# Last FFN token chunk 512 wide with its norms in place by groups, and the last head's projection pieces placed earlier

## What was changed

The FFN's last 512 tokens become one chunk (`k` = 3) of 512-wide tiles for row blocks 0 to 23; blocks 24 to 31 are computed 256 wide, first the first half of the tokens, then the second half (`k` = 4). So there are 264 late tiles for 288. The items of FFN chunks 0 and 1 are taken at one to a tile from tile 193 on (two at every eighth tile below 224), those of chunk 2 at one to a tile beside them. The last two norms, one for each half of 256 tokens, are done in place by groups of 4, 7, 7, 7 and 7 row blocks: of the first half three groups on VectorE between the last six tiles and two on GpSimd, of the second half all five on VectorE; SyncE issues their stores, behind its loads. In slot 31, eight of the 16 projection pieces are placed in the first five of its 20 steps and eight in the other fifteen, where they were spread evenly; the first half's loads of the attention output stand with the ninth piece, as before.

```diff
-N_TILE = 288
+N_TILE = 264
...
-            for x in pieces[i * len(pieces) // n:(i + 1) * len(pieces) // n]:
+            if s == NH - 1:
+                some = pieces[8 * i // 5:8 * (i + 1) // 5] if i < 5 else pieces[
+                    8 + 8 * (i - 5) // 15:8 + 8 * (i - 4) // 15]
+            else:
+                some = pieces[i * len(pieces) // n:(i + 1) * len(pieces) // n]
+            for x in some:
...
-        + [("f", k, w) for w in range(32) for k in (0, 1)] + [("f", k, w) for k in (2, 3, 4) for w in range(32)])
-def tokens(stage, k):
-    return (k * 512, 512) if stage == "w" or k < 3 else (768 + k * 256, 256)
+        + [("f", k, w) for w in range(32) for k in (0, 1)] + [("f", 2, w) for w in range(32)]
+        + [("f", 3, w) for w in range(32)] + [("f", 4, w) for w in range(24, 32)])
+def tokens(stage, k, w=0):
+    if stage == "f" and k >= 3 and w >= 24:
+        return 768 + k * 256, 256
+    return k * 512, 512
+GROUPS = [(0, 4), (4, 11), (11, 18), (18, 25), (25, 32)]
+N_BY_V = (3, 5)
...
 def norm_items():
-    queue, out = [], []
+    queue, kept, out = [], [], []
     for u in range(N_TILE):
-        n = 1 if u < 192 and u % 8 or 224 <= u < 256 else 2
-        out.append(queue[:n] if len(queue) else [])
-        queue = queue[n:]
-        for m, at in enumerate(SUMS_AT):
+        n = 2 if u < 224 and u % 8 == 0 else 1
+        out.append(kept[:1] + queue[:n])
+        kept, queue = kept[1:], queue[n:]
+        for m, at in enumerate(SUMS_AT[:7]):
             if at == u:
-                queue += [(m, w) for w in range(32)]
-    queue += [(8, w) for w in range(32)]
-    return out + [queue]
+                (kept if m == 6 else queue).extend((m, w) for w in range(32))
+    assert not queue + kept
+    return out
 ITEMS = norm_items()
 ITEM_NO = {x: i for i, x in enumerate(x for y in ITEMS for x in y)}
+N_ITEM = len(ITEM_NO)
+LOADS = [x for y in ITEMS for x in y if x[0] < 6]
+LOAD_NO = {x: i for i, x in enumerate(LOADS)}
...
+    def last_blocks(w0, w1, half):
+        y, w = (YX, w0) if w1 <= 4 else (YF, w0 - 4)
+        return y[:, w * 512:(w + w1 - w0) * 512].rearrange("p (w s) -> p w s", w=w1 - w0)[
+            :, :, half * 256:half * 256 + 256]
     def sum_of(u):
         stage, k, w = LATE[u]
         if u < 192:
             return XA[u % 3][:]
         if k == 2:
             return YF[:, w * 512:w * 512 + 512]
-        if k == 4:
-            return YF[:, 6144 + w * 256:6400 + w * 256]
-        return YX[:, w * 256:w * 256 + 256] if w < 8 else YF[:, (w - 8) * 256:(w - 7) * 256]
+        y = YX[:, w * 512:w * 512 + 512] if w < 4 else YF[:, (w - 4) * 512:(w - 3) * 512]
+        return y[:, columns(u)]
...
-            if (stage, k) == ("f", 3) and w >= 8:
-                v.wait_ge(v_ny, ITEM_NO[6, (w - 8) // 2] + 1)
-            if (stage, k) == ("f", 4):
-                v.wait_ge(v_ny, ITEM_NO[6, 12 + w // 2] + 1)
+            if (stage, k) == ("f", 3) and w >= 4:
+                v.wait_ge(v_ny, ITEM_NO[6, w - 4] + 1)
...
+        def last_group(half, i):
+            m = 7 + half
+            y = last_blocks(*GROUPS[i], half)
+            shape = [128, GROUPS[i][1] - GROUPS[i][0], 256]
+            cols = norm_columns(m)
+            if i == 0:
+                v.wait_ge(v_mv, 4 * m + 4)
+                v.wait_ge(v_acs, LAST_OF[m] + 1)
+                v.wait_ge(a_sq, LAST_OF[m] + 1)
+            v.tensor_tensor(y, y, MEAN[1][:, cols].unsqueeze(1).broadcast_to(shape),
                             op=ALU.subtract).then_inc(v_sub, 1)
-            if w == 0:
-                v.wait_ge(a_r, 9)
-            v.wait_ge(v_sub, ITEM_NO[8, 0] + w // 8 + 1)
-            v.tensor_tensor(y, y, RSTD[0][:, 0:256].unsqueeze(1).broadcast_to([128, 8, 256]),
-                            op=ALU.mult).then_inc(v_ny, 1)
+            if i == 0:
+                v.wait_ge(a_r, m + 1)
+            v.wait_ge(v_sub, N_ITEM + half * N_BY_V[0] + i + 1)
+            v.tensor_tensor(y, y, RSTD[1][:, cols].unsqueeze(1).broadcast_to(shape), op=ALU.mult).then_inc(v_grp, 1)
...
+            if u >= N_TILE - 6 and (u - N_TILE + 6) % 2 == 0:
+                last_group(0, (u - N_TILE + 6) // 2)
         add_squares(N_TILE - 1)
         moments(8)
-        for w in range(0, 32, 8):
-            last_items(w)
+        for i in range(N_BY_V[1]):
+            last_group(1, i)
...
+        for half in range(2):
+            for i, (w0, w1) in enumerate(GROUPS):
+                if i < N_BY_V[half]:
+                    y.wait_ge(v_grp, half * N_BY_V[0] + i + 1)
+                else:
+                    y.wait_ge(g_grp, half * (5 - N_BY_V[0]) + i - N_BY_V[half] + 1)
+                y.dma_start(out=o_out[w0:w1, :, 1536 + half * 256:1792 + half * 256].rearrange("w p s -> p w s"),
+                            in_=last_blocks(w0, w1, half)).then_inc(l_out, 16)
...
+        def last_group(half, i):
+            m = 7 + half
+            w0, w1 = GROUPS[i]
+            cols = norm_columns(m)
+            g.wait_ge(v_mv, 4 * m + 4)
+            g.wait_ge(v_acs, LAST_OF[m] + 1)
+            g.wait_ge(a_sq, LAST_OF[m] + 1)
+            y, shape = last_blocks(w0, w1, half), [128, w1 - w0, 256]
+            g.tensor_tensor(y, y, MEAN[1][:, cols].unsqueeze(1).broadcast_to(shape), op=ALU.subtract).then_inc(g_sub, 1)
+            g.wait_ge(a_r, m + 1)
+            g.wait_ge(g_sub, half * (5 - N_BY_V[0]) + i - N_BY_V[half] + 1)
+            g.tensor_tensor(y, y, RSTD[1][:, cols].unsqueeze(1).broadcast_to(shape), op=ALU.mult).then_inc(g_grp, 1)
         for u in range(N_TILE):
             if u < 192:
                 tile_store(u)
             for m, w in ITEMS[u]:
                 item_store(ITEM_NO[m, w], m, w)
-        for w in range(0, 32, 8):
-            last_store(w)
+        for half in range(2):
+            for i in range(N_BY_V[half], 5):
+                last_group(half, i)
```

More of the change, by code:

```diff
@@ L237, in build_nc @@
     v_acs, v_acq, t_stat, v_mv, a_r = sem("v_acs"), sem("v_acq"), sem("t_stat"), sem("v_mv"), sem("a_r")
+    v_grp, g_grp, g_sub = sem("v_grp"), sem("g_grp"), sem("g_sub")
     a_ln, v_sub, v_ny, a_y1 = sem("a_ln"), sem("v_sub"), sem("v_ny"), sem("a_y1")
@@ L294, in build_nc, with rows @@
     HALF = [XT[:, p * IC * 1024:(p + 1) * IC * 1024] for p in range(2)]
-    def rows(k, c, stage="w"):
-        t0, nt = tokens(stage, k)
+    def rows(k, c, stage="w", w=0):
+        t0, nt = tokens(stage, k, w)
         c0 = c * 1024 + t0 % 1024
@@ L331, in strip_landed, with norm_acc, norm_columns, columns @@
             eng.wait_ge(l_sg[n % 4], 16 * (n // 4 - 15))
+    def norm_acc(m):
+        return 1 if m == 8 else NORMS[m][1] % 2
+    def norm_columns(m):
+        return slice((m - 7) * 256, (m - 6) * 256) if m >= 7 else slice(0, 512)
     def width(u):
-        return tokens(*LATE[u][:2])[1]
+        return tokens(*LATE[u])[1]
+    def columns(u):
+        t0, nt = tokens(*LATE[u])
+        return slice(t0 % 512, t0 % 512 + nt)
+    def last_blocks(w0, w1, half):
+        y, w = (YX, w0) if w1 <= 4 else (YF, w0 - 4)
+        return y[:, w * 512:(w + w1 - w0) * 512].rearrange("p (w s) -> p w s", w=w1 - w0)[
+            :, :, half * 256:half * 256 + 256]
     def sum_of(u):
@@ L483, in late @@
                         t.wait_ge(g_att, NG - 3 + k)
-                mm = t.matmul(LATE_BANKS[u % 6][:, 0:width(u)], strip(n)[:, c * 128:(c + 1) * 128], rows(k, c, stage),
+                mm = t.matmul(LATE_BANKS[u % 6][:, 0:width(u)], strip(n)[:, c * 128:(c + 1) * 128], rows(k, c, stage, w),
                               start=(c == 0), stop=(c == IC - 1))
@@ L489, in sums @@
         def sums(m):
-            k = NORMS[m][1] % 2
+            k = norm_acc(m)
             t.wait_ge(v_acs, LAST_OF[m] + 1)
@@ L497, in sums @@
                 t.wait_ge(v_mv, 4 * m)
-            n = tokens(*NORMS[m])[1]
-            t.matmul(PV[0][:, 0:n], ONE32[:], ACS[k][:, 0:n], start=True, stop=True)
-            t.matmul(PV[1][:, 0:n], ONE32[:], ACQ[k][:, 0:n], start=True, stop=True).then_inc(t_stat, 1)
+            cols = norm_columns(m)
+            n = cols.stop - cols.start
+            t.matmul(PV[0][:, 0:n], ONE32[:], ACS[k][:, cols], start=True, stop=True)
+            t.matmul(PV[1][:, 0:n], ONE32[:], ACQ[k][:, cols], start=True, stop=True).then_inc(t_stat, 1)
         for x in STEPS:
@@ L648, in add_squares @@
         def add_squares(u):
-            k, w, nt = LATE[u][1] % 2, LATE[u][2], width(u)
+            k, w = LATE[u][1] % 2 if u < N_TILE - 8 else 1, LATE[u][2]
+            acq, sq = ACQ[k][:, columns(u)], SQ[u % 2][:, 0:width(u)]
             v.wait_ge(a_sq, u + 1)
@@ L653, in add_squares @@
                     v.wait_ge(t_stat, norm_before(u) + 1)
-                v.tensor_copy(ACQ[k][:, 0:nt], SQ[u % 2][:, 0:nt]).then_inc(v_acq, 1)
+                v.tensor_copy(acq, sq).then_inc(v_acq, 1)
             else:
                 v.wait_ge(v_acq, u)
```

(76 more changed lines are left out.)

## What the kernel has to compute

```python
def attention(x, wq, wk, wv, wo):          # 32 heads of 128, 8 key/value heads, causal, rotary
    ...
    return out @ wo.T

def ffn(input, weight, scale_param):
    row_scale = jnp.clip(jnp.mean(jnp.abs(weight), axis=1), 1e-08, None)
    binary_weight = jnp.sign(weight / row_scale[:, None])
    out = jnp.einsum('bsi,oi->bso', input, binary_weight)
    out = out * row_scale[None, None, :] * scale_param[None, None, :]
    return jnp.nan_to_num(out, nan=0.0, posinf=1000000.0, neginf=-1000000.0)

x = layernorm(x + attention(x, wq, wk, wv, wo))    # x: (8, 2048, 4096), no weights in the norm
x = layernorm(x + ffn(x, weight, scale_param))
```

## Where the time went without the edit

| what | value |
|---|---|
| median of three runs | 3861.13 us |
| the profiled execution's own time | 3855.35 us |
| its span in the trace (slowest core) | 3853.8 us |
| TensorE matmuls busy | 3680.7 us (96%) |
| VectorE busy | 2445.5 us (63%) |
| ScalarE busy | 1198.7 us (31%) |
| GpSimd busy | 670.8 us (17%) |
| granted TensorE clock, mean of a core | 0.982 to 0.984 |

### Its profile

One profiled execution on the slowest core, in us unless ns is written; L12 is line 12 of the kernel. 1 busy time (PEld: TensorE's weight loads), 2 busy tenths in 40 slices (PEclk: granted clock), 3 DMA queues, 4 the chain that ended last, 5 costly groups with the idle time before them and its releaser, 6 DMA issues.

```text
span 3853.8 us, 59949 instructions; the slowest of 8 cores (3838.6 to 3853.8 us)
## 1 busy us (share of the span) xinstructions
PE 3680.7 (96%) x18340; PEld 1787.0 (46%) x18340; DVE 2445.5 (63%) x3600; ACT 1198.7 (31%) x1859; POOL 670.8 (17%) x1070
## 2 busy tenths in 40 slices
PE   4899999999999999999979999999999999999896
PEld 1344444444444444444434444444444444444785
DVE  0377887878878788786873333345445656577876
ACT  0045445554454545545550000111111111100110
POOL 4012221221222212221220000111111111111120
PEclk8899999999999999999999999999999999999998
DMA  9744544444443534443274444588996667588875
GB/s 150 118 86 81 99 80 88 82 90 91 89 91 70 96 74 89 79 80 72 56 228 159 153 152 153 175 229 239 235 222 171 200 196 205 157 261 257 251 228 167
DMA packets 198632, 558.67 MB, mean 145 GB/s; under 512 B 25136, under 2 KB 52272, under 8 KB 183088
## 3 DMA queue, kind: packets, MB, share of 16 engines
q0 software_dynamic: 65952, 251.73, 30.2%
q1 hardware_dynamic: 132368, 303.11, 28.3%
HBM read 538.53 MB, written 184.03 MB: 187 GB/s over the span
## 4 chain that ended last, share of the span: by engine, by line
PE 83%; DMA 6%; DVE 5%; issue 3%; ACT 1%; SPq 1%; another core or an unknown queue 1%; POOL 0%; DVEq 0%; ACTq 0%; POOLq 0%
PE pj L387 31%; PE sr L484 25%; PE pj L484 12%; PE sr L413 6%; PE pv L431 5%; DMA out<-ny 3%; DMA xtb<-xt 1%; PE sr L376 1%; SPq L850 1%; DVE tf L623 1%; PE pj L376 1%; DVE yfb L694 1%; DMA xl<-yf_scr 1%; PE sr L440 1%
## 5 line engine op out<-in xcount | busy, mean ns | idle before, releaser
L387 PE MATMUL pj<-xtb,ws 128*128 128x512 bf16 x5760 | 1347.6, 380 | 3.6 <-DVE qt L551 3.4
L387 PEld LDWEIGHTS pj<-xtb,ws 128*128 128x128 bf16 x5760 | 559.7, 98 | 651.6 <-issue 12.3
L484 PE MATMUL sr<-xtb,sgb 128*128 128x512 bf16 (+1 forms) x3456 | 605.1, 337 | 5.9 <-DMA sgb<-sgn_scr 5.7
L484 PE MATMUL sr<-xtb,ws 128*128 128x512 bf16 x2688 | 585.2, 380 | 0.0
L753 ACT ACTIVATE pb<-sr 128x1024 bf16<-128x1024 f32 x384 | 389.2, 1020 | 292.3 <-PE sr L413 161.6
L484 PEld LDWEIGHTS sr<-xtb,sgb 128*128 128x128 fp8e4 x3456 | 339.5, 98 | 269.2 <-issue 10.3
L573 DVE TENSOR_TENSOR acc<-acc,pb 128x512 f32<-128x512 f32 (+1 forms) x512 | 337.5, 659 | 118.7 <-ACT pb L753 56.5
L484 PEld LDWEIGHTS sr<-xtb,ws 128*128 128x128 bf16 x2688 | 263.4, 98 | 318.9 <-issue 3.0
L413 PE MATMUL sr<-qt,kt 128*128 128x512 bf16 (+3 forms) x1280 | 340.6, 348 | 24.0 <-ACT pb L750 10.8
L810 ACT ACTIVATE sq<-xa 128x512 f32<-128x512 f32 x192 | 121.3, 632 | 774.2 <-DVE xa L640 515.4
L576 DVE TENSOR_TENSOR acc<-acc,pb 128x512 f32<-128x512 f32 (+2 forms) x544 | 313.3, 576 | 59.1 <-DVE acc L573 3.2
(11 more groups left out here) (103 smaller groups left out, 3015.0 us busy)
## 6 DMA issues: line engine op xcount, KB each, us to landing
ws<-wo_scr SPq DMA_DIRECT2D x64, 1024.0 KB, 6.4
sgb<-sgn_scr SPq DMA_DIRECT2D x128, 512.0 KB, 6.2
wf<-wf_s POOLq DMA_DIRECT2D x64, 512.0 KB, 5.5
wo_scr<-wo_s POOLq DMA_DIRECT2D x32, 1024.0 KB, 15.7
xn<-xt SPq DMA_DIRECT2D x128, 256.0 KB, 5.6
xa_scr<-xa POOLq DMA_DIRECT2D x128, 256.0 KB, 6.1
xl<-xa_scr SPq DMA_DIRECT2D x128, 256.0 KB, 6.8
y_scr<-ny POOLq DMA_DIRECT2D x128, 256.0 KB, 6.8
```

The costliest lines, as they stand in the source:

```text
L387: mm = t.matmul(proj_bank(tile), WS[n % 2][:, c * 128:(c + 1) * 128], rows(ch, c), start=(c == 0), stop=(c == IC - 1))
L484: mm = t.matmul(LATE_BANKS[u % 6][:, 0:width(u)], strip(n)[:, c * 128:(c + 1) * 128], rows(k, c, stage), start=(c == 0), stop=(c == IC - 1))
```

## On the chip

Change in run time: +0.42%.

The kernel became slower: the ratio of its time to the kernel before is 1.0042, with a 95% interval of 1.0028 to 1.0055, about 16 us.

A forecast was written before the change was run, and what follows sets the result against it. The prediction took TensorE as the limit at the end, interrupted by waits for others. Its terms, -10 - 9 - 1 - 2 + 3 + 2 - 2, gave -19 us, and -22 with a median possibly 3 us high: 3839 us, range 3827 to 3856.

The forecast's parts named there:

- the median before might lie high: Whole kernel: the median before, 3848.64 to 3864.44 us over its sets, may lie some 3 us high, taking -19 to -22.
- Halving the items before the chunk saves the 10.3 us wait for the squares: Stretch before the last FFN chunk: half the norm items, so most of TensorE's 10.3 us wait should go; -10 us.
- Fewer strips save most of 9.6 us of strip waits: Late FFN tiles: 24 of 64 sign strip loads are dropped, so most of TensorE's 9.6 us wait should go; -9 us.
- A lag of VectorE at the first half's sum costs 3 us: Last chunk, two items to a tile with three output buffers: VectorE lags at the first half's sum; +3 us.
- VectorE's three groups among the last tiles cost 2 us: Last tiles: VectorE's three norm groups of the first half, placed among them, cost an estimated 2 us.
- GpSimd's share is done by the end, so it is free: Tail: GpSimd's share of the norms should be done by then; no us were counted for it.
- The prediction's own rival: Kernel's end: VectorE and GpSimd slow each other, doubled output stores pile up; over 30 us, about 3870 us; slower: 0.04.
- With fewer idle spells some 2 us of clock come back: Late stretch with clock at 0.96: fewer TensorE idle spells return some 2 us of clock; -2 us.
- The earlier projection pieces gain 2 us: Attention output wait of 13.6 us: first half's loads start some 4 us earlier, counted as an estimated 2 us; -2 us.
- A 256-column matmul costs nearly half of a 512-column one, so the columns bring 1 us: Late FFN tiles: a 256-column matmul takes 0.108 us, nearly half a wide one, so columns bring some 1 us; -1 us.

## Afterwards

### Why the prediction was wrong

The forecast was 3839 us: 19 us saved, and 3 us more because the median before might lie high. Measured was a ratio of 1.0042 (1.0028 to 1.0055), 16 us lost, outside the range of 3827 to 3856 us. The mean of 3868.1 us lies outside it too. By its chances the forecast gave 0.41 to a change within 0.5% either way, which is where the ratio lies.

**The main cause is in the last FFN chunk: norm items beside the eight narrow tiles of its first half, and GpSimd's operations after them.** The chunk, from the sum of the chunk before it to the last sum, took 258.1 us instead of 238.0 as a mean of the cores. With the six reloaded norm items left out that stood beside the narrow tiles, the stretch up to the first half's sum fell from 213.3 to 194.5 us and the whole kernel became faster than the one before (0.9974, 0.9960 to 0.9988). With the items kept and only done before the narrow tiles, three cores came to 193.6 to 195.4 us too, though two others rose to 237.0 and 232.6 us. With the six items and GpSimd's arithmetic both left out, the stage from the first half's sum to the last sum fell from 44.0 to 31.6 us, and the kernel took 0.9928 (0.9905 to 0.9951). The runs without the six items leave out work, so their ratios show where the time went and not what a complete kernel would reach.

Point by point:

- **Halving the items before the chunk saves the 10.3 us wait for the squares.** Right: the wait is gone on every core (6.0 to 11.6 us before). On cores 0 to 5 the time from the start of the output projection (its third tile) to that sum fell by 6.7 to 11.5 us. As a mean of all eight the sum came only 6.1 us earlier, since on cores 6 and 7 this stretch grew by 10.8 and 5.6 us, with waits of 3.5 to 7.6 us for output strips; why these came was not tried. One row was misread: the 8.5 us that TensorE idles from 3470 to 3580 us are not spread over the stretch but are the beginning of that same wait. The wide tiles before it ran without a gap.
- **Fewer strips save most of 9.6 us of strip waits.** This is the step that failed first. The count of strips was taken for the cause of the waits. What matters is the work beside a tile in the time of that tile. The 24 wide tiles run without a wait on every core. But the change also puts two norm items beside each of the first narrow tiles, where the kernel before had one of 512 columns or two of 256. VectorE's work there takes 4.5 us to a tile of 3.5 us. It waited for its three output buffers besides (17.8 us in ten waits from 3720 us to the last sum, 11.7 us of it beside the narrow tiles), SyncE held the next strip behind VectorE, and a strip took 8.0 us to land as a median, no longer than beside the wide tiles (7.7 us) but over two narrow tiles long. The slowest core's strip waits went from 9.6 to 25.1 us. Each item is 512 wide: 256 KB of store each and 256 KB of reload for one, with a 512 KB strip and a 128 KB residual, 1.4 MB in 3.5 us, and the most that a window of 100 us shows on the slowest core of either kernel is 268 GB/s, which is 0.9 MB in 3.5 us. Leaving the six items out took away VectorE's work, the held buffers and the traffic at once, so how the loss divides among the three was not shown.
- **A lag of VectorE at the first half's sum costs 3 us.** This term was mis-sized: it saw the two items beside "the last wide chunk" only, and without the six items the stretch is 18.8 us shorter.
- **VectorE's three groups among the last tiles cost 2 us.** The size was off: with GpSimd idle the last sum waits 6.4 us, where it waited 2.6 before, so 3.8 us.
- **GpSimd's share is done by the end, so it is free.** It was done, and it was not free. Its four operations of 4 us held four VectorE operations of 0.42 us for 3.30, 3.94, 4.18 and 3.60 us, 13.3 us more in all; leaving them out gave back 10.9 to 12.4 us of the stage. The prediction's own rival, that the two engines slow each other, was half right. Its other half, stores that pile up behind the last tile, did not happen: from the last sum to the end it is 27.5 us against 29.0 before.
- **With fewer idle spells some 2 us of clock come back.** There were more idle spells, and the clock fell instead: from 0.96 in the 40 us after 3740 us before to 0.83 from 3780 to 3800 us and 0.77 in the last 21 us before the last sum. A narrow tile of 3.65 us took 6.30 us at 3786.39 us, after an idle spell of 3.66 us.
- **The earlier projection pieces gain 2 us.** They gain nothing that could be measured: placed so in the kernel before, they gave 0.9998 (0.9963 to 1.0032). The wait for the attention output fell from 13.6 to 6.8 us on one core, and the stage behind it started no earlier (2020.9 against 2020.1 us, mean of four cores), so the wait had moved.
- **A 256-column matmul costs nearly half of a 512-column one, so the columns bring 1 us.** Right in the cost: four narrow tiles in a row took 14.14 us, 3.5 us each, where a wide one takes 6.9 us. The whole chunk without the two causes takes 225.1 us against 238.0. So up to 13 us lay in the fewer strips and wider tiles, some of it work left out, beside the 6.1 us in front of the chunk; the new waits were larger.

What stays open: why the slowest core falls behind the others. In the kernel after and in each of its five variants one or both cores of a pair (6 and 7, once 4 and 5) needed 5 to 41 us more than the rest from the third tile of the output projection to the sum before the last chunk, and at least one of the pair waited for output strips between 2700 and 2880 us. In the one trace of the kernel before no core waited for these strips. One trace is too few to put this down to the change, and no run here isolates it.

### What to carry to other kernels

Where the tiles of a stage change width, count the side work for each tile anew: one item per tile is twice the load when the tile takes half the time, and only the stretch where that happens shows it. Set the vector engine's work for a tile, and the time that the output buffers are held, against the length of the tile. Don't give GpSimd elementwise work on SBUF beside a VectorE on whose operations TensorE waits; here each operation of 4 us cost VectorE some 3.3 us. And where one queue issues both the loads that wait for an engine and those that don't, a lag of that engine becomes a late load.

### What the runs showed of the hardware

- Four VectorE operations with two SBUF inputs ended 0.27 to 0.29 us after the GpSimd operation that they met, whatever the point at which they had started; a VectorE operation that reads PSUM took 0.47 us under the same GpSimd operation.
- With the reloaded norm items done before the narrow tiles, and no more work, the stretch from the sum before the last chunk to the first half's sum took 193.6 us on one core and 237.0 us on another in the same execution; with six of them left out, all cores lay within 5.8 us. The two slow cores were 6 and 7, on which the kernel after waits for output strips earlier on.
- Strips of 512 KB took 7.7 us to land beside wide tiles, where TensorE waited for none, and 8.0 us beside narrow ones, where it did: the landing time alone doesn't tell whether it hurts.
- A wait of 13.6 us for one load halved without the next stage starting earlier (2020.1 against 2020.9 us, mean of four cores).
